# A decoder layer on one core: the experts' weights loaded from step 24 and split from step 26, six pieces in eight steps

## The edit

The weights' first loads move from step 36 to step 24, and their splits from steps 38 to 61 into steps 26 to 55 without the steps whose number leaves 0 or 1 when divided by 8: six pieces in eight steps. The first loads wait for the last mixer tile's matmul only, and each split waits for what still uses the memory that it writes: all splits for the last gated tile, those of experts 6 and 7 for the mixer's end. Some mixer buffers change places, so that those in use last lie at the end of the region.

```diff
@@
+EARLY_PIECES = 3 * 6
@@
+WEIGHTS_FROM = tile_step(NT - 1) + 4
@@ middle_order
-        if n == LAST_MIXER + 4:
+        if n == WEIGHTS_FROM:
             for i in range(W_RING):
                 yield "load_weights", i
-        elif n >= LAST_MIXER + 6 and piece < PIECES:
+        elif n >= WEIGHTS_FROM + 2 and n % PAIRS_B > 1 and piece < PIECES:
             yield "split_weights", piece
             if W_RING <= piece + 2 < PIECES:
                 yield "load_weights", piece + 2
@@ the mixer's buffers
-        mix_params = msb("mix_params", [P, N_MIX])      # first of the region
         hT = msb("hT", [P, 2, P])
...
-        split_qk = msb("split_qk", [P, 2, 2, S], F32R)  # between rot and rsc
...
         state = msb("state", [P, DI])
+        yoff = msb("yoff", [P, DI])
+        mix_params = msb("mix_params", [P, N_MIX])
+        split_qk = msb("split_qk", [P, 2, 2, S], F32R)
         y = msb("y", [P, 2, TPS, DI])
         ysq = msb("ysq", [P, DI])
-        yoff = msb("yoff", [P, DI])
@@ sync_program, load_weights
-                q.wait_ge(s["x1"], NT)
-                q.wait_ge(s["q_mm"], B)
-                q.wait_ge(a["qw0"], 32 * B // 2)
-                q.wait_ge(a["qw1"], 32 * B // 2)
+                q.wait_ge(s["y_mm"], NT)
                 q.wait_ge(s["w_lo"], n - W_RING + 1)
@@ scalar_program, split_weights
+                q.wait_ge(s["y_gated"], NT)
+                if n >= EARLY_PIECES:
+                    q.wait_ge(s["x1"], NT)
+                    q.wait_ge(s["q_mm"], B)
+                    q.wait_ge(a["qw0"], 32 * B // 2)
+                    q.wait_ge(a["qw1"], 32 * B // 2)
                 q.wait_ge(a[f"e{n % W_RING}"], 16 * (n // W_RING + 1))
                 C.activation(head, raw, ACT.Identity).then_inc(s["w_hi"], 1)
```

More of the change, by code:

```diff
@@ L410, in msb @@
             return mixer.enter_context(nc.sbuf_tensor(name, shape, dt))
-        mix_params = msb("mix_params", [P, N_MIX])
-        rope_cs = mix_params[:, ROPE_CS].rearrange("p (i n) -> p i n", i=2)
-        w_out = mix_params[:, W_O_MIX].rearrange("p (c n) -> p c n", c=2)
-        neg_a = mix_params[:, A_LOG]
         hT = msb("hT", [P, 2, P])
@@ L437, in build @@
         state = msb("state", [P, DI])
+        yoff = msb("yoff", [P, DI])
+        mix_params = msb("mix_params", [P, N_MIX])
+        rope_cs = mix_params[:, ROPE_CS].rearrange("p (i n) -> p i n", i=2)
+        w_out = mix_params[:, W_O_MIX].rearrange("p (c n) -> p c n", c=2)
+        neg_a = mix_params[:, A_LOG]
+        split_qk = msb("split_qk", [P, 2, 2, S], F32R)
         y = msb("y", [P, 2, TPS, DI])
         ysq = msb("ysq", [P, DI])
-        yoff = msb("yoff", [P, DI])
         x1T = msb("x1T", [P, S])
```

## What the kernel has to compute

```python
x = layernorm(x + mixer(x))            # state-space mixer: 4 heads, state 32, d_inner 256
x = layernorm(x + xattn(x, ctx))       # 16 heads of width 8, softmax over 256 keys
x = layernorm(x + ffn(x))              # 8 experts, the best 2 per token, FF = 512
# ffn, for a token's expert e with the softmaxed weight g:
#   g * ((silu(h @ w0[e]) * (h @ w1[e])) @ wo[e])
```

## The kernel as it stood

| What | Value |
|---|---|
| Time, median of 3 runs (lowest, highest) | 413.52 us (412.23, 413.95) |
| The profiled execution: its time, its span | 416.34 us, 414.0 us |
| Busy: TensorE, VectorE, ScalarE, GpSimd | 84%, 71%, 57%, 56% |
| Exponentials of a step, ScalarE (L1513) | 64 times, 1021 ns each |
| Maxima of a step, VectorE (L1203) | 64 times, 1219 ns each |
| Head of a piece, ScalarE (L1546) | 24 times, 622 ns each, started from 209.6 to 264.1 us |
| Rest of a piece, GpSimd (L1710) | 24 times, 1271 ns each |
| Scatter issue, GpSimd (L1698) | 32 times, 996 ns each, with 0.30 us between two of them |

### One profiled run, no edit

The page is one execution under the profiler, slowest core; times in us unless marked ns, Lnnn a source line. Parts: engine busy times, 40 slices in busy tenths (PEclk is TensorE's granted clock), DMA queues, the critical chain, the costliest instruction groups (busy, mean ns, idle before and its releaser), DMA issues.

```text
span 414.0 us, 8987 instructions
## 1 busy us (share of the span) xinstructions
PE 348.3 (84%) x2849; PEld 238.0 (57%) x2849; DVE 295.8 (71%) x836; ACT 235.1 (57%) x460; POOL 230.4 (56%) x341
## 2 busy tenths in 40 slices
PE   1999977888877899888887899989999999999900
PEld 0666645546433455454443445458779899899800
DVE  3555645888788758888889836567787777877737
ACT  2677645432667536646477777654546565665514
POOL 2660598855354425163649797836766545445525
PEclk9999999999999859999999999999999999999955
DMA  8933321636515031040823444311112221111054
GB/s 265 340 103 105 97 81 58 201 103 181 173 33 170 3 96 47 20 151 5 261 64 105 141 127 121 81 36 39 54 47 84 79 53 40 52 53 35 32 172 145
DMA packets 44460, 41.96 MB, mean 101 GB/s; under 512 B 4560, under 2 KB 38416, under 8 KB 44416
## 3 DMA queue, kind: packets, MB, share of 16 engines
q1 hardware_dynamic: 41136, 35.10, 28.4%
q0 software_dynamic: 2272, 4.69, 3.2%
q10 hardware_dynamic: 1008, 1.61, 1.1%
HBM read 26.36 MB, written 14.75 MB: 99 GB/s over the span
## 4 chain that ended last, share of the span: by engine, by line
PE 46%; DVE 19%; POOL 13%; issue 11%; DMA 4%; ACT 4%; SPq 2%; ACTq 0%; POOLq 0%; DVEq 0%
PE banks L1010 10%; DVE nm L1203 7%; PE banks L1037 4%; POOL slots_dram L1698 4%; PE banks L695 4%; PE banks L852 3%; PE banks L1025 3%; PE banks L900 2%; PE banks L752 2%; DVE ctx_in L1145 2%; PE banks L1038 2%; PE banks L930 1%; PE banks L799 1%; DMA scores_in<-slots_dram 1%; ACT probs_all L1513 1%
## 5 line engine op out<-in xcount | busy, mean ns | idle before, releaser
L1203 DVE TENSOR_REDUCE nm<-banks 128x4 f32<-128x1024 f32 x64 | 78.0, 1219 | 14.3 <-PE banks L843 13.6
L1513 ACT ACTIVATE probs_all<-banks 128x1024 f32<-128x1024 f32 x64 | 65.3, 1021 | 33.9 <-PE banks L852 33.5
L1010 PE MATMUL banks<-w_split,scores_in 128*128 x234 | 64.3, 410 | 0.0
L852 PE MATMUL banks<-scores_in 32*128 32x256 f32 x256 | 33.1, 334 | 16.8 <-DVE nm L1203 11.1
L1335 DVE TENSOR_TENSOR ctx_in<-ctx_in,banks 128x512 f32<-128x512 f32 x39 | 26.8, 687 | 26.6 <-ACT ctx_in L1560 26.6
L1010 PEld LDWEIGHTS banks<-w_split,scores_in 128*128 128x128 f32 x234 | 40.9, 189 | 7.3 <-issue 0.5
L1698 POOL DMA_INDIRECT slots_dram<-rows,place_u x32 | 31.9, 996 | 23.6 <-DVE count L1295 16.2
L1720 POOL DMA_INDIRECT y_dram<-x,scatter_u x39 | 38.4, 986 | 11.4 <-POOL x L1716 10.0
L852 PEld LDWEIGHTS banks<-scores_in 32*128 32x128 f32 x256 | 20.2, 188 | 40.4 <-DVE nm L1203 20.3
L1560 ACT ACTIVATE ctx_in<-banks 128x512 f32<-128x512 f32 x39 | 23.3, 598 | 35.2 <-PE banks L1010 35.2
L900 PE MATMUL banks<-probs_all,vals 128*9 128x256 f32 x512 | 41.4, 396 | 0.2
(11 more groups left out here) (228 smaller groups left out, 800.8 us busy)
## 6 DMA issues: line engine op xcount, KB each, us to landing
scores_in<-k_dram SPq DMA_DIRECT2D x32, 128.0 KB, 2.7
scores_in<-q_dram SPq DMA_DIRECT2D x32, 128.0 KB, 2.9
ctx_in<-in_L_ffn_w SPq DMA_DIRECT2D x16, 256.0 KB, 2.8
cs_wide<-cs_dram SPq DMA_DIRECT2D x14, 256.0 KB, 3.6
scores_in<-slots_dram SPq DMA_DIRECT2D x39, 65.0 KB, 1.9
k_dram<-split_qk SPq DMA_DIRECT2D x8, 256.0 KB, 2.5
q_dram<-split_qk SPq DMA_DIRECT2D x8, 256.0 KB, 2.3
ctx_in<-in_L_ffn_wo SPq DMA_DIRECT2D x8, 256.0 KB, 3.0
```

Of the source, the lines that this page charges most:

```text
L852: return TE.matmul(EXPS[:, i * BANK + k * S:i * BANK + (k + 1) * S], keys[rows_j, ring, r, k * P:(k + 1) * P], queries[rows_j, ring, r, :] ...
L1010: m = TE.matmul(up_bank(i, j), xT[:, i % XT, xh, :], all_weights[:, c + j * FF:][:, bass.ds(expert_at[i], FF)], start=n == 0, stop=n == 2)
L1203: V.tensor_reduce(most, maxima_of(n).rearrange("p (j k q) -> p j k q", j=2, k=TPS), AX_X, ALU.max, negate=True).then_inc(s["nmax"], 1)
L1513: C.activation(probs(n).rearrange("p j k q -> p (j k q)"), EXPS, ACT.Exp, scale=SCALE).then_inc(s["probs"], 1)
```

## Expected

No engine was taken as always full: VectorE led to step 51, then TensorE, with ScalarE's waits for pieces on top. 413.5 - 2.9 (waits) + 0.3 (layer norm delay) = 410.9 us, between 408.4 and 413.8.

## Timing with the edit

The kernel now needs 0.61% more time.

| | before | after |
|---|---|---|
| Median (lowest, highest), 37 executions each | 413.86 us (412.23, 420.19) | 416.71 us (413.9, 425.86) |
| Ratio after/before, 95% interval | | 1.0061 (1.0043 to 1.0079) |
| Profiled execution: time, span | 416.34, 414.0 us | 421.69, 420.3 us |
| Mean granted TensorE clock of the profiled execution | 0.961 | 0.933 |

The change made the kernel slower by 0.6%, some 2.5 us, where 410.9 us and a gain were forecast.

A forecast was written before the change was run, and what follows sets the result against it.

The forecast's parts named there:

- the price of six more splits in steps 26 to 31: Attention steps 26 to 31: the added splits fit on ScalarE and GpSimd; only 0.3 us charged, for the layer norm's delay.
- That the two engines can hold the splits: Steps 26 to 31: six splits add 3.7 us on ScalarE (busy 11.82 of 20) and 7.6 on GpSimd (9.47 of 20).
- A delay of 1.3 us from the one split ahead of the layer norm, mostly inside the slack of two steps, 0.3 us: GpSimd, last batch's layer norm: one split ahead delays it 1.3 us, mostly absorbed by slack; 0.3 us charged.
- VectorE leads up to step 51: Attention steps to 51: VectorE's maxima lead, busy 16.86 of 20 us from 180 and 16.55 of 19 from 216; TensorE afterwards.
- All four waits of ScalarE for a piece go, 4.4 us: Attention: ScalarE's four waits for late-loaded pieces, behind GpSimd's scatters every eighth step, all vanish, 4.4 us together.
- 60 to 70% of that comes out, 2.9 us: Attention steps: of the 4.4 us of waits, 2.9 us shortens the kernel, as VectorE or TensorE bounds the rest.
- The stretch behind step 55 loses its splits, worth little: Attention behind step 55: removing the splits there gains little, because TensorE bounds that stretch.
- The way to the other side that was named: Steps 26 to 31: splits delay norm and expert choice, TensorE waits about 0.8 us in five steps; 415.5 us, slower chance 0.11.

## Review

### Why the prediction was wrong

The forecast was 410.9 us from 413.5; the kernel became slower, 416.71 us against 413.86 (ratio 1.0061). The step that failed is the price of six more splits in steps 26 to 31: 0.3 us, because ScalarE and GpSimd had the time for them. The main cause of the loss is that GpSimd's part of these splits (the rests) held up VectorE's layer norm of the last mixer batch, 2.52 us in place of 0.59, and that TensorE waited behind it and its clock fell to half: steps 28 to 32 took 14.06 us in place of 9.09.

- **That the two engines can hold the splits** was right as a count and wrong as a cost. GpSimd was idle from 189 to 195 us before, and its rests fit in there. But each held up certain operations of VectorE as long as it ran (the maxima, which read PSUM, kept their 1.2 us beside them). The two scalings of the last mixer batch's layer norm took 0.59 us before and 2.52 us beside three rests in a row. TensorE waited 1.47 and 0.69 us for them and for the maxima behind them, and its clock fell to half until 200 us. Steps 28 to 32 took 14.06 us in place of 9.09. With those rests told to wait until the layer norm is written, everything else left alone, the scalings took 0.60 us, the four steps 9.52 us, and the time fell to a ratio of 0.9967 (0.9921 to 1.0013) to the kernel before: about 3.9 us below the changed kernel. With operations of the rest's kind added alone to the kernel before, the scalings took 2.06 us.
- **A delay of 1.3 us from the one split ahead of the layer norm, mostly inside the slack of two steps, 0.3 us**: right in kind. The reciprocal root ended 1.2 us later (190.19 against 189.00), and with the hold-up taken away steps 24 to 32 were 0.66 us longer than before. The harm came from the splits behind it on GpSimd, which the sum did not price.
- **Half the loss in these steps is the clock.** The forecast had no term for it. With three matmuls of no use put into TensorE's gap, the clock stayed full and the steps took 11.66 us: 2.4 us of the 4.97 are the half clock, 2.6 us the hold-up. In both profiles of the changed kernel the clock then fell twice more (about 215 and 238 us), and steps 32 to 40 took 20.2 and 19.7 us in place of 17.1. In the one profile with the layer norm no longer held up, none of these falls is there and the steps took 17.15 us. What brings the later falls isn't shown; the one at about 238 us also came in the profile with three matmuls, where the first was missing.
- **Over whole executions the loss goes with the clock.** The mean clock is on record for 49 executions of the kernel before and 39 of the changed one. Between 0.951 and 0.963 lie 27 and 17 of them, with medians of 415.92 and 416.2 us. Above lie 22 of the kernel before and none of the changed one, below none of the former and 22 of the latter. So at an equal clock the hold-up about uses up what the spacing gives, and the 2.5 us come with the lower clock; how much of it the first fall brings was not measured.
- **VectorE leads up to step 51**: not plainly. From 180 to 200 us before, TensorE was busy 17.33 us and VectorE 16.86. The forecast didn't rest on it alone.
- **All four waits of ScalarE for a piece go, 4.4 us**: nearly. Between steps 44 and 60 they are gone; one of 1.1 us came at 211.6 us, where a load issued right behind those of the last keys and queries took 5.70 us, and one of 1.3 us at the first piece.
- **60 to 70% of that comes out, 2.9 us**: right in size. Without the hold-up, steps 40 to 63 took 51.91 us against 55.56, 3.65 us less, and step 63 came 3.1 us earlier. But the reason is shared. The kernel before already had such a hold-up where VectorE compares the chosen experts (two tiny operations of 128 x 16) beside a row of splits, and the spacing eased it. VectorE's rows before, then after:

```profile
221.35 1.78 DVE L1261 TENSOR_TENSOR choice<-rest,topi 128x16 f32<-128x16 f32 x2
...
239.35 2.46 DVE L1261 TENSOR_TENSOR choice<-rest,topi 128x16 f32<-128x16 f32 x2
...
258.46 3.25 DVE L1261 TENSOR_TENSOR choice<-rest,topi 128x16 f32<-128x16 f32 x2
```
```profile
229.28 0.88 DVE L1260 TENSOR_TENSOR choice<-rest,topi 128x16 f32<-128x16 f32 x2
...
247.78 0.46 DVE L1260 TENSOR_TENSOR choice<-rest,topi 128x16 f32<-128x16 f32 x2
...
265.53 0.25 DVE L1260 TENSOR_TENSOR choice<-rest,topi 128x16 f32<-128x16 f32 x2
```

  These took 7.49 us in all before and 1.59 after. How the gain divides between them and the waits for pieces was not tried. The row of 3.25 us stood in the chain of waits of before (3.18 us from 258.55), for work that takes 0.25 us when GpSimd is quiet: the sign that was overlooked.
- **The stretch behind step 55 loses its splits, worth little**: it got 1.2 us shorter, steps 56 to 63 taking 16.17 us in place of 17.36. They took 16.17 us too in a kernel with the same spacing and splits up to step 63, so the missing splits are not the reason.
- **The way to the other side that was named** (GpSimd's splits hold up the last batch's norm, TensorE waits in order, 415.5 us) was the one that came, and got 0.11. But it came by an operation of VectorE that took longer and not by work queued on GpSimd, in one place with gaps of 1.47 and 0.69 us and not in five steps of 0.8, and with a fall of the clock that it did not have; that 415.5 lies near the measured 416.71 is in part luck.
- **The spacing by itself is not shown to pay.** With the same spacing but splits from step 34 to 63, the kernel took 418.73 us, ratio 1.0114 (1.0053 to 1.0175). About 1.6 us of that is the same hold-up at the end: the last layer norm of the attention took 2.51 us in place of 0.60 beside the last two rests, and TensorE stood still for 1.52 us. Another 2.9 us are lost in steps 32 to 40 (20.02 us against 17.14), where the first piece landed late. Against these stand 3.4 us gained in steps 40 to 63, and falls of the clock ahead of all that was moved; what these are worth is not shown.

The hold-up fits what the Trainium skill states in "SBUF — State Buffer", section "SBUF: two separate sides": a VectorE operation in a two-port mode, or one with two inputs in SBUF against a GpSimd operation that reads SBUF, and GpSimd's operations take a shared port pair as an exclusive lock, and the loser blocks for the whole instruction. In which mode the scalings ran no trace here shows; their lengths agree: a scaling whose shortest duration is 0.33 us took up to 1.30 us beside rests of 1.27 us, and the two together took 0.60 us with those rests held back.

### What to carry to other kernels

Before work is moved onto GpSimd's idle time, look at what VectorE does there: some of its operations get longer beside GpSimd's (here those from SBUF to SBUF), and VectorE doesn't show as idle, so compare the shortest and the longest duration of one line (0.16 and 3.17 us for the comparisons of the chosen experts before the change) and not the waits. Then ask how near TensorE is to a gap there: a layer norm held up by 1.9 us cost 5 us in these steps, about half of it because the clock went down behind it. A wait that lets the critical operation of VectorE go first can be worth more than an early start: here it took the ratio from 1.0061 to 0.9967, though the interval of the latter still reaches 1.0013.

### What the runs showed of the hardware

- Two scalings beside three rests that were queued without a gap took 2.52 us, the time of two rests (0.59 us without them). VectorE got its turn after each one and didn't wait for the whole row of 3.73 us.
- TensorE's granted clock fell from 1.00 to 0.50, the level of 1.2 GHz, behind gaps of 1.47 and 0.69 us (1.44 and 0.70 in the second profile of the changed kernel), and stayed at 1.00 with the first of them filled by matmuls of no use. "TensorE: Matmul & The Clock Gate" of the Trainium skill, section "What's actually happening", has the gate go by how busy the engine has lately been; the traces agree, as the same hold-up brought the fall with the gap open and none with it filled.
- The mean clock varies between executions of one kernel, and the time with it. On one chip the kernel before took 412.1 to 413.36 us in the seven executions with a mean clock of 0.973 or 0.974, and 413.71 to 419.46 us in the twelve at 0.967 or below. The changed kernel had 0.963 at most.
